# Cross attention pipelined across rounds, with the product of unit u-2 ahead of the transposition of unit u-1

**Trace summary.** The page is one execution under the profiler, slowest core; times in us unless marked ns, Lnnn a source line. Parts: engine busy times, 40 slices in busy tenths (PEclk is TensorE's granted clock), DMA queues, the critical chain, the costliest instruction groups (busy, mean ns, idle before and its releaser), DMA issues. The chain is left out here.

```text
span 1012.7 us, 13639 instructions
## 1 busy us (share of the span) xinstructions
PE 894.1 (88%) x4736; PEld 749.5 (74%) x4736; DVE 533.2 (53%) x1158; ACT 245.1 (24%) x516; POOL 271.5 (27%) x210
## 2 busy tenths in 40 slices
PE   3496797998979899589998588999999999989997
PEld 2376686776868685465564468999999999967786
DVE  5971456557565473455661678322222222247787
ACT  2120321323222323535656132000000000032322
POOL 0601504105050200052323302343434343103333
PEclk9796799899989999759999697999999999999999
DMA  8032210202011000544540301122222220000001
GB/s 315 7 135 75 75 38 20 74 0 93 0 52 41 1 1 0 130 100 96 112 111 3 99 28 42 42 59 65 61 63 63 62 65 18 0 1 1 22 22 41
DMA packets 49734, 56.58 MB, mean 56 GB/s; under 512 B 5536, under 2 KB 34080, under 8 KB 49184
## 3 DMA queue, kind: packets, MB, share of 16 engines
q1 hardware_dynamic: 47648, 55.89, 18.8%
q0 software_dynamic: 2048, 0.20, 0.2%
HBM read 41.20 MB, written 2.10 MB: 43 GB/s over the span
## 5 line engine op out<-in xcount | busy, mean ns | idle before, releaser
L1343 DVE SCALAR_TENSOR_TENSOR acc<-ps,w,acc 128x384 f32<-128x384 f32 x128 | 78.7, 618 | 180.6 <-PE ps L1420 180.6
L1070 DVE CUSTOM_DVE_ANT_0 ps<-ps,tri 128x128 f32<-128x128 f32 (+3 forms) x128 | 62.4, 506 | 53.5 <-PE ps L937 53.3
L1420 PE MATMUL ps<-expert_hi,xn3T_hi 128*128 128x384 f32 x256 | 87.4, 341 | 0.0
L1420 PE MATMUL ps<-expert_hi,xn3T_lo 128*128 128x384 f32 x256 | 87.2, 341 | 0.0
L1420 PE MATMUL ps<-expert_lo,xn3T_hi 128*128 128x384 f32 x256 | 87.1, 340 | 0.0
L1420 PE MATMUL ps<-Wv_hi,xn3T_hi 128*128 128x384 f32 x256 | 85.6, 334 | 0.0
L1420 PE MATMUL ps<-Wv_hi,xn3T_lo 128*128 128x384 f32 x256 | 85.6, 334 | 0.0
L1420 PE MATMUL ps<-Wv_lo,xn3T_hi 128*128 128x384 f32 x256 | 85.6, 334 | 0.0
L1634 DVE SCALAR_TENSOR_TENSOR x<-ps,w,x 128x512 f32<-128x512 f32 x96 | 68.3, 749 | 19.5 <-PE ps L1539 19.5
L937 PE MATMUL ps<-k,q 96*128 96x128 f32 (+3 forms) x128 | 54.6, 440 | 16.7 <-DMA k<-kT_hi 9.9
L1549 ACT COPY qkT<-ps 128x512 f32<-128x512 f32 x4 | 2.2, 594 | 261.1 <-PE ps L1490 261.1
(11 more groups left out here) (316 smaller groups left out, 2203.0 us busy)
## 6 DMA issues: line engine op xcount, KB each, us to landing
ctx_raw<-in_ctx_dram SPq DMA_DIRECT2D x10, 1024.0 KB, 5.4
mask_rows<-in_mask_dram SPq DMA_DIRECT2D x4, 1024.0 KB, 9.8
q<-qT_hi SPq DMA_DIRECT2D x32, 128.0 KB, 2.4
k<-kT_hi SPq DMA_DIRECT2D x32, 128.0 KB, 2.7
expert_raw<-in_qp_dram SPq DMA_DIRECT2D x16, 256.0 KB, 3.0
expert_raw<-in_kp_dram SPq DMA_DIRECT2D x16, 256.0 KB, 3.4
expert_raw<-in_vp_dram SPq DMA_DIRECT2D x16, 256.0 KB, 4.0
expert_out_raw<-in_op_dram SPq DMA_DIRECT2D x16, 256.0 KB, 4.3
```

Source lines behind the costliest of these rows:

```text
L1070: dve.tensor_tensor_reduce(out=ps[:, ROW + t % 2, 0:n], in0=ps[:, ROW + t % 2, 0:n], in1=tri[:, S - n:S], scale=1.0, scalar=LOWEST, op0=AL ...
L1343: dve.scalar_tensor_tensor(out=y[:, t], in0=ps[:, (t + 4) % 8, 0:Q3], scalar=w[:, t, bass.ds(r * 2 + (j - 2), 1)], in1=y[:, t], op0=ALU.mu ...
L1420: ins = pe.matmul(ps[:, (t + 4) % 8, 0:Q3], a[:, d, tile(t)], b[j][:, d], start=i == 0, stop=i == 3 * DC - 1)
```

**Starting point.**

- measured time, median of 3 runs: 1014.37 us
- the profiled execution's own time: 1014.53 us
- its span in the trace: 1012.7 us
- mean granted TensorE clock: 0.934
- TensorE busy: 894.1 us (88%)
- VectorE busy: 533.2 us (53%)
- ScalarE busy: 245.1 us (24%)
- GpSimd busy: 271.5 us (27%)
- ScalarE's table load ahead of the first exponential of a round: 1.28 us
- copy that makes a high half of the weights, subtraction that makes a low half: 0.58 us, 0.68 us
- first score of cross attention: 105.9 us from the start of the span
- first matmul of the stage behind it: 348.8 us

**Reference program.**

```python
# x [2, 512, 512], context [2, 8192, 512], mask [512, 8192], all widths D = 512, one head of width 512
def cross_attention(query, key, value, mask, Wq, bq, Wk, bk, Wv, bv):
    q = query @ Wq + bq
    k = key @ Wk + bk
    v = value @ Wv + bv
    scores = where(mask, q @ k.T / sqrt(dk), -inf)
    return softmax(scores) @ v

x = x + cross_attention(layernorm(x), ctx, ctx, mask, Wq, bq, Wk, bk, Wv, bv)
x = x + latent_attention(layernorm(x), W_dq, W_uq, W_dkv, W_uk, W_uv, W_o)   # 16 heads of 32, causal
x = x + expert_block(layernorm(x), sim_matrix, gates, q_proj, k_proj, v_proj, o_proj)  # 16 experts
```

**Patch.** Every round now has 8 steps and no drain: the products of units 6 and 7 and the transposition of unit 7 are done in steps 0 and 1 of the next round, and behind the loop for the last round. The first round stands ahead of the loop as code of its own, so the number of rounds is at least 1. In each step the product of unit u-2 goes ahead of the transposition of unit u-1, and on VectorE the addition of unit u-2 ahead of the low half of unit u-1. The running maximum is no longer held with its constant `c`: `shift` holds one negated maximum per round and unit, written by one operation in place of four, and the correction is an exponential on ScalarE of two neighbouring columns of it. The running sum of weights moves to GpSimd, once a round for all units. GpSimd makes the bias in four parts and splits each sequence's context as soon as the products of the previous round on that sequence are done.

```diff
@@ -264,6 +264,7 @@
                 link(dve.tensor_reduce(rank[:], grid[:], AX.X, ALU.add))
                 link(dve.tensor_tensor(number[:], act_f[:], iota[:], ALU.mult))
                 link(dve.tensor_reduce(total[:], act_f[:], AX.X, ALU.add))
+                link(dve.tensor_scalar(total[:], total[:], 1.0, None, ALU.max))
...
@@ -360,8 +361,8 @@
         p = m.sb("probs", [P, 2, KB])
         pThi = m.sb("probsT_hi", [P, 2, KB], F32R)
         pTlo = m.sb("probsT_lo", [P, 2, KB], F32R)
-        rmax, mnew, nb, dm = (m.sb(n, [P, NT]) for n in ("rmax", "mnew", "nb", "dm"))
-        corr, rsum = m.sb("corr", [P, NT]), m.sb("rsum", [P, NT])
+        rmax = m.sb("rmax", [P, NT])
+        shift, corr, rsum = (m.sb(n, [P, NT, NB + 1]) for n in ("shift", "corr", "rsum"))
...
-        GROUP = 4
+        GROUP = 5
         def taken(eng, step):
-            count = eng.value_load(live[0:1, NB + 1:NB + 2], min_val=0, max_val=NB)
-            with eng.Fori(0, NB // GROUP) as g:
+            count = eng.value_load(live[0:1, NB + 1:NB + 2], min_val=1, max_val=NB)
+            step(1)
+            with eng.Fori(0, (NB - 1) // GROUP) as g:
                 group = g * GROUP
-                with eng.If(count > group):
-                    with eng.Fori(1, GROUP + 1) as k:
+                with eng.If(count > group + 1):
+                    with eng.Fori(2, GROUP + 2) as k:
                         with eng.If(count > group + k - 1):
                             step(group + k)
...
                     for s in range(B):
                         if not first:
                             sp.wait_ge(turned[s], r * DC + DC)
@@ -418,7 +419,7 @@
                         sp.dma_start(raw[:, s], context[s, b]).then_inc(ctx_in[s], 16)
                         if s == 0:
                             if not first:
-                                sp.wait_ge(bias_ready, r + 1)
+                                sp.wait_ge(bias_ready, r * QT)
                                 apart(sp, T["waited"])
                             sp.dma_start(mask[:], masks[b]).then_inc(mblk_in, 16)
@@ -432,26 +433,55 @@
             def _(pool):
                 for s in range(B):
...
+                def mask_bias(r, q):
+                    if q == 0:
+                        pool.wait_ge(mblk_in, r * 16 + 16)
+                        apart(pool, T["waited"])
+                    pool.wait_ge(score_read, r * NT + (QT + q + 1 - NT))
+                    apart(pool, T["waited"])
+                    pool.tensor_scalar(bias[:, q], mask[:, q], BIG, -BIG, ALU.mult, ALU.add).then_inc(bias_ready, 1)
+                def context_split(r, s):
+                    pool.wait_ge(ctx_in[s], r * 16 + 16)
+                    pool.wait_ge(pv_ready, r * NT + (s + 1) * QT - NT)
+                    apart(pool, T["waited"])
+                    pool.tensor_copy(chi[:, s], raw[:, s]).then_inc(split[s], 1)
+                    pool.wait_ge(split[s], r * 2 + 1)
+                    pool.tensor_tensor(clo[:, s], raw[:, s], chi[:, s].bitcast(F32), ALU.subtract).then_inc(split[s], 1)
+                def weights_sum(r):
+                    pool.wait_ge(corr_ready, r * NT)
+                    pool.wait_ge(p_ready, r * NT)
+                    apart(pool, T["waited"])
+                    pool.tensor_tensor(l_run[:].unsqueeze(2), l_run[:].unsqueeze(2), corr[:, :, bass.ds(r - 1, 1)],
+                                       ALU.mult).then_inc(l_step, 1)
+                    pool.wait_ge(l_step, r * 2 - 1)
+                    apart(pool, T["waited"])
+                    pool.tensor_tensor(l_run[:].unsqueeze(2), l_run[:].unsqueeze(2), rsum[:, :, bass.ds(r - 1, 1)],
+                                       ALU.add).then_inc(l_step, 1)
+                    pool.wait_ge(l_step, r * 2)
+                    apart(pool, T["waited"])
                 def step(r):
-                    pool.wait_ge(mblk_in, r * 16 + 16)
-                    pool.wait_ge(score_read, r * NT)
-                    apart(pool, T["waited"])
-                    pool.tensor_scalar(bias[:], mask[:], BIG, -BIG, ALU.mult, ALU.add).then_inc(bias_ready, 1)
-                    for s in range(B):
-                        pool.wait_ge(ctx_in[s], r * 16 + 16)
-                        pool.wait_ge(pv_ready, r * NT)
-                        apart(pool, T["waited"])
-                        pool.tensor_copy(chi[:, s], raw[:, s]).then_inc(split[s], 1)
-                        pool.wait_ge(split[s], r * 2 + 1)
-                        pool.tensor_tensor(clo[:, s], raw[:, s], chi[:, s].bitcast(F32),
-                                           ALU.subtract).then_inc(split[s], 1)
-
-                taken(pool, step)
+                    first = isinstance(r, int)
+                    mask_bias(r, 0)
+                    mask_bias(r, 1)
+                    context_split(r, 0)
+                    mask_bias(r, 2)
+                    mask_bias(r, 3)
+                    if not first:
+                        weights_sum(r)
+                    context_split(r, 1)
+                count = taken(pool, step)
+                weights_sum(count + 1)
             @block.tensor
             def _(pe):
@@ -491,7 +521,7 @@
                     ins.then_inc(pt_ready, 1)
                 def value(r, u):
-                    s = u // QT
+                    s = u % NT // QT
                     if u % QT == 0:
                         pe.wait_ge(split[s], r * 2 + 2)
                     pe.wait_ge(ptlo_ready, r * NT + u + 1)
@@ -505,19 +535,22 @@
                     ins.then_inc(pv_ready, 1)
                 def step(r):
-                    for u in range(NT + 2):
-                        if u < NT:
-                            score(r, u)
+                    first = isinstance(r, int)
+                    for u in range(NT):
+                        score(r, u)
                         for k in TURNS.get(u, ()):
                             turn(r + k[0], *k[1:])
-                        if 1 <= u <= NT:
+                        if u >= 2 or not first:
+                            value(r, u - 2)
+                        if u >= 1 or not first:
                             turn_probs(r, u - 1)
-                        if u >= 2:
-                            value(r, u - 2)
...
+                count = taken(pe, step)
+                value(count + 1, -2)
+                turn_probs(count + 1, -1)
+                value(count + 1, -1)
...
                 def probs(r, u):
-                    act.wait_ge(nb_ready, r * 2 * NT + 2 * u + 2)
-                    if u == 0:
-                        act.wait_ge(acc_done, r * NT)
-                        act.wait_ge(l_done, r * NT)
-                    act.activation(p[:, u % 2], p[:, u % 2], ACT.Exp, bias=nb[:, u:u + 1], scale=1.0,
-                                   accum_out=rsum[:, u:u + 1]).then_inc(p_ready, 1)
-                    act.activation(corr[:, u:u + 1], dm[:, u:u + 1], ACT.Exp).then_inc(corr_ready, 1)
+                    act.wait_ge(shift_ready, r * NT + u + 1)
+                    act.activation(p[:, u % 2], p[:, u % 2], ACT.Exp, bias=shift[:, u, bass.ds(r, 1)], scale=1.0,
+                                   accum_out=rsum[:, u, bass.ds(r, 1)]).then_inc(p_ready, 1)
+                    act.activation(corr[:, u, bass.ds(r, 1)], shift[:, u, bass.ds(r - 1, 1)], ACT.Exp,
+                                   bias=shift[:, u, bass.ds(r, 1)], scale=-1.0).then_inc(corr_ready, 1)
...
                 def step(r):
-                    for u in range(NT + 1):
-                        if u < NT:
-                            probs(r, u)
+                    first = isinstance(r, int)
+                    for u in range(NT):
+                        probs(r, u)
                         for k in TURNS.get(u, ()):
                             context_hi(r + k[0], *k[1:])
-                        if u >= 1:
+                        if u >= 1 or not first:
                             probs_hi(r, u - 1)
                 for g in range(DC):
                     context_hi(1, 0, g)
-                taken(act, step)
+                count = taken(act, step)
+                probs_hi(count + 1, -1)
...
                 def row_max(r, u):
-                    if u == 0:
-                        dve.wait_ge(bias_ready, r + 1)
-                        dve.wait_ge(corr_ready, r * NT)
+                    if u < QT:
+                        dve.wait_ge(bias_ready, r * QT + u + 1 - QT)
                     dve.wait_ge(score_ready, r * NT + u + 1)
                     dve.wait_ge(pt_ready, r * NT + u - 1)
                     apart(dve, T["waited"])
@@ -587,14 +616,8 @@
                                              scale=1.0, scalar=LOWEST, op0=ALU.add, op1=ALU.max,
                                              accum_out=rmax[:, u:u + 1]).then_inc(score_read, 1)
                     dve.wait_ge(score_read, r * NT + u + 1)
```

(98 more changed lines are left out.)

**Effect.** The edit saved 2.9% of the run time.

The changed kernel takes 985.02 us (median of 4 runs, 984.12 to 987.3) against 1015.12 us before (median of 4): a ratio of 0.9709, 95% interval 0.9683 to 0.9735. It is 30 us faster, inside the range of 981 to 999 us.

The account below looks back on a forecast made before the run. Cross attention was taken as bound by TensorE, losing time only at seams between rounds. Gains of 26 and 3 us less losses of 2.6 and 1.5 us gave 25 us, so 989 us, range 981 to 999.

Parts of the forecast that it names:

- Three seams close because the last products of a round stand behind the first scores of the next: Between rounds of cross attention: overlapping rounds should close three seams of about 8.6 us each, 26 us gained.
- the 4.50 us hang on held operations: TensorE's idle time before unit 0's transposition at a seam, said to hang on VectorE's one-column operations.
- the operation of 3.49 us: A VectorE one-column operation at the seam, said to end with the GpSimd operation that runs beside it.
- The first round's start: In cross attention's first round: a wait of 3.1 us and scores at the lower clock behind it; 3 us expected back.
- The last drain and the loop's end: After the last round: products right behind transpositions lose some 2.6 us; leaving the loop may cost another 1.5 us.
- steady units stay gapless: Inside rounds: a 2.8 us score lies between transposition and product, so TensorE should have no gaps.
- The strongest way to a slower kernel: Inside rounds: VectorE held behind GpSimd's splits, 32 units at 1.3 us, about 1031 us; chance of slower 0.02.
- The table load: At a seam: a load of 1.28 us said to come on top of the 4.50 us.
- 8.6 us a seam: Cost of one seam between rounds: TensorE's idle times, twelve score matmuls at the lower clock, and a longer transposition.

**Why the prediction's time was right and its reason only in part.**

The time forecast was 989 us, with a range of 981 to 999, and 985.0 us was measured, so the sum held. The largest term held in size; the step that credits it to the overlap of the rounds failed, and smaller terms were off.

**The main cause of the gain.** VectorE's short chain for the running maximum had one-column operations that read two tensors in SBUF. Started beside GpSimd's context splits or mask operation, they lasted until GpSimd's operation ended: 1.8 to 3.5 us in place of 0.15 to 0.22 us. They stood between a score and its exponential, and at the seam between rounds TensorE had nothing else to do: 4.50 us idle at a round's start, up to 0.8 and 0.6 us in the drain, and then scores at a lower granted clock (0.52 from 178.80 to 183.93). In the kernel before, at the second round's start, these rows of GpSimd, VectorE and ScalarE stand ahead of the transposition that waits 4.50 us and starts at 178.03:

```profile
169.21 4.59 POOL L451 TENSOR_TENSOR ctx_lo<-ctx_raw,ctx_hi 128x2048 fp32r<-128x2048 f32 x1
173.74 1.89 POOL L449 CAST ctx_hi<-ctx_raw 128x2048 fp32r<-128x2048 f32 x1
...
170.86 2.95 DVE L590 SCALAR_TENSOR_TENSOR mnew<-rmax,c,m_run 128x1 f32<-128x1 f32 x1
173.85 1.80 DVE L593 TENSOR_TENSOR nb<-c,mnew 128x1 f32<-128x1 f32 x1
...
175.87 1.28 ACT L540 ACT_TABLE_LOAD   x1 [14.55 <-DVE dm L594]
177.16 0.72 ACT L540 ACTIVATE probs<-probs,nb 128x512 f32<-128x512 f32 x1
```

The change writes one shift that reads one tensor and takes the second value as its scalar. With that shift alone put into the kernel before (rounds still drained, splits, table loads and the order in a step as they were) the kernel took 984.5 us, as fast as the full change at 985.0. With the same shift in the form that reads two tensors it took 1001.2 us. So the form of one operation, with all else the same, is shown to be worth 16.7 us. The other 13.9 us, up to the 1015.1 us of the kernel before, go with the rest of the old chain, and how is read from the traces: `nb` also read two tensors and was held a second time, 1.80 us at the round's start, where TensorE's wait was 4.50 us against 2.55 us with the two-tensor shift, and 1.82 us in the drain (from 157.25), where the first operation of the chain had run ahead of GpSimd's mask operation. No run takes the operations of the chain out one at a time. The Trainium skill, page "SBUF — State Buffer", section "Who interferes with whom", states the rule behind it: a VectorE instruction with two SBUF inputs takes its second through an interface shared with GpSimd, contends with a GpSimd instruction that reads SBUF, and whoever comes second is blocked fully. The traces agree: the two-tensor shift started at 169.99 beside a split and ended with it at 172.8, 2.81 us, while the one-tensor shift never took over 0.22 us.

**"Three seams close because the last products of a round stand behind the first scores of the next", 26 us.** The size was right: from the first matmul of the score of unit 3 in one round to that in the next took 60.63, 59.64 and 60.25 us before and 51.45 us after, 26.2 us in all. The credit was wrong. With the rounds drained again, the order in a step put back too, and the rest of the change kept, the same stretches took 51.50, 51.74 and 51.72 us and the kernel 983.6 us, no slower than with overlap: 25.6 of the 26.2 us came without it. The forecast did see that the 4.50 us hang on held operations, but the sum gave their replacement no term at the seams. It also pointed at the wrong one: the operation of 3.49 us belongs to unit 1, whose transposition waited for nothing, and the 4.50 us ahead of unit 0's transposition follow from the two holds of 2.95 and 1.80 us above.

The overlap is a second way to hide the hold, and a worse one in the order of a step that the change has. With overlap and the rest of the change kept and VectorE's old chain put back, the stretches took 53.15, 54.53 and 54.58 us, 18.3 us less in all than before, and the kernel 995.2 us, with 4.0 us of idle time at the first round's start and six waits of 1.05 to 1.53 us inside the rounds. How much of the 18.3 us is the overlap's and how much that of the earlier splits and of the first round's own code is not shown, nor is the old chain with overlap in the old order. The two remedies don't add up; where the first is in place the second has next to nothing left to gain.

**The first round's start, 3 us expected.** This term was sized too small. The stretch from the first score to the fourth went from 21.49 to 15.44 us, 6.1 us. The idle time of 3.07 us went entirely, and the third score, which had run at a granted clock below full speed behind it, took 2.87 us in place of 4.44. Part of that is not the change's: the first 24 score matmuls took 8.48 us before and 7.37 us after, with the same work of TensorE ahead of them, because the clock rose at about 112.0 us in one trace and 109.5 in the other. In the kernel with overlap and VectorE's old chain they took 7.05 us, and in the one with drained rounds and the old order 8.19 us, so this part varies from trace to trace and does not follow the change.

**The last drain and the loop's end, 2.6 and 1.5 us lost.** The drain waits 1.48 and 1.76 us, 3.2 us in all. Leaving the loop cost nothing: TensorE's idle time ahead of the next stage fell from 2.84 to 1.37 us. Together the stretch from the score of unit 3 in the last round to the next stage grew by 2.2 us, not by 4.1.

**The order in a step.** That steady units stay gapless was right: there is no wait in any round. The new order, which the change is named for, gains nothing here, and its one effect is in the drain. With the old order back and overlap kept the kernel took 983.6 us, with 0.75 us of waiting there; the difference of 1.4 us lies within the intervals of both. Where all four rounds drain it is clear of noise: 995.9 us in the new order and 983.6 us in the old one.

**The strongest way to a slower kernel**, that VectorE would be held behind GpSimd's splits inside the rounds, does exist, but not in this kernel: it needs the two-tensor operations. With them put back into the overlapped rounds it appears, six times at 1.05 to 1.53 us and not 32 times at 1.3 us. (32 units at 1.3 us less 26 us would give about 1030 us, not 1031.)

**The table load** of 1.28 us ahead of a round's first exponential was said to come on top, but the sum of 8.6 us a seam holds no term for it, rightly: it lies within the 4.50 us. There it is on the path, between the end of the held operations and the exponential (175.87 to 177.15). It is no wait without the hold: with the one-tensor shift alone all four loads stay, and the transposition behind the exponential waits for nothing. The first round's own code makes it happen once in cross attention in place of four times, which was worth little once the hold was gone: the kernel with one load, drained rounds and the old order took 983.6 us, the one with the shift alone and four loads 984.5 us.

**What to carry to other kernels.**

When a tiny operation sometimes lasts microseconds, look at what GpSimd does in the same stretch, and at whether the operation reads two SBUF tensors. A scalar form of the same arithmetic may be worth more than a new schedule. Test a change that does several things by putting its smallest part alone into the kernel before. Two ways of hiding the same wait are worth one of them.

**What the runs showed of the hardware.**

- A hold can be far longer than the held operation. A 128x1 subtraction, 0.15 us by itself, took 4.49 us (112.43 to 116.92) beside a split that ran from 112.39 to 116.90, in the run with overlap and the old chain.
- A VectorE operation with one input in PSUM and one in SBUF was not held: the masked maximum took 0.69 us at 176.03, in the kernel before, beside a split that ran from 175.71 to 180.23. Nor was a one-column copy there (0.15 us at 175.75).
- TensorE's granted clock fell behind idle times of 2.55 to 4.50 us in some rounds, and was 1.00 in the whole stretch from 156 to 309 us after the change. With the two-tensor shift, the score behind the first wait of 2.55 us took 4.06 us at a mean of 0.68, and that behind the next one 2.87 us at 1.00. Of the 16.7 us between the two forms of the shift 11.2 us are idle time, in four waits of 2.55 to 3.58 us; most of the rest is matmuls at the lower clock behind the first two.
